# The last edge records of an adjacency scan stored from two queues, and the first attention opened on 24 of its 40 chunks

**Profile.** How to read it: one execution, slowest core, us unless ns; L and a number is a source line. 1 busy time by engine, 2 the same in 40 slices (tenths; PEclk the granted TensorE clock), 3 DMA queues, 4 the chain that set the end, 5 groups by cost and what they waited for, 6 DMA issues and landing times. The chain is left out here.

```text
span 1135.4 us, 15107 instructions
## 1 busy us (share of the span) xinstructions
PE 612.2 (54%) x3134; PEld 452.2 (40%) x3134; DVE 723.7 (64%) x1750; ACT 410.1 (36%) x935; POOL 477.7 (42%) x589
## 2 busy tenths in 40 slices
PE   0187666665114583298283385196787663096330
PEld 0065444443013342244262263174566442076330
DVE  2668999999925695797997544557534555512117
ACT  0279777773005212003284543044442003283000
POOL 1124445445554076008870047200037772077760
PEclk9998887776555595598696555556898777597555
DMA  6957798883252032001110011000133220000003
GB/s 254 427 195 266 308 357 347 337 346 122 53 125 72 5 81 70 1 1 31 39 34 1 3 26 48 19 2 25 54 110 87 79 76 23 2 2 2 2 0 148
DMA packets 41678, 118.73 MB, mean 105 GB/s; under 512 B 19446, under 2 KB 29148, under 8 KB 36324
## 3 DMA queue, kind: packets, MB, share of 16 engines
q1 hardware_dynamic: 17076, 79.02, 18.0%
q0 software_dynamic: 19168, 30.18, 9.4%
q10 hardware_dynamic: 5328, 8.39, 2.0%
HBM read 107.20 MB, written 15.71 MB: 108 GB/s over the span
## 5 line engine op out<-in xcount | busy, mean ns | idle before, releaser
L1038 POOL DMA_INDIRECT l_rows<-table,l_rec_next x80 | 105.6, 1320 | 95.6 <-PE bank L1314 72.2
L1575 POOL DMA_INDIRECT far_rows<-table,l_rec x64 | 65.2, 1018 | 139.1 <-issue 138.8
L1713 POOL DMA_INDIRECT far_rows<-table,l_rec x80 | 83.6, 1045 | 73.2 <-issue 73.2
L1505 DVE TENSOR_TENSOR acc<-acc,bank 128x264 f32 (+1 forms) x160 | 57.2, 358 | 31.7 <-PE bank L1314 24.7
L1038 POOL DMA_INDIRECT hbuf<-table,l_rec_next x48 | 49.3, 1027 | 57.3 <-PE bank L1314 38.4
L671 POOL DMA_DIRECT2D table<-row x32 | 18.1, 565 | 114.6 <-ACT row L455 65.8
L1607 PE MATMUL bank<-far_rows,l_place 128*128 128x256 f32 x128 | 44.7, 524 | 33.6 <-DVE acc L1652 18.7
L1810 DVE TENSOR_TENSOR l_masked<-l_hot,far_rows 128x128 f32<-128x128 f32 x20 | 5.1, 289 | 86.8 <-DMA far_rows<-table,l_rec 86.5
L1652 DVE TENSOR_TENSOR acc<-acc,bank 128x256 f32 x80 | 33.7, 421 | 41.5 <-issue 21.9
L567 PE MATMUL bank<-W0T,row 128*128 128x272 f32 x128 | 49.8, 526 | 11.6 <-ACT row L457 11.6
L1774 PE MATMUL bank<-l_masked,far_rows 128*128 128x32 f32 x160 | 31.0, 364 | 44.6 <-DVE l_masked L1810 44.6
(11 more groups left out here) (346 smaller groups left out, 1959.2 us busy)
## 6 DMA issues: line engine op xcount, KB each, us to landing
adj_rows<-in_adj_dram SPq DMA_DIRECT2D x12, 2048.0 KB, 11.8
hbuf<-in_adj_dram SPq DMA_DIRECT2D x8, 2048.0 KB, 10.8
acc<-in_adj_dram SPq DMA_DIRECT2D x8, 2048.0 KB, 12.7
gathered_rows<-in_adj_dram SPq DMA_DIRECT2D x4, 2048.0 KB, 7.8
table<-row POOLq DMA_DIRECT2D x32, 136.0 KB, 6.5
nT<-_L_gnn_neigh_turned_dram ACTq DMA_DIRECT2D x16, 256.0 KB, 12.9
x<-in_x_dram ACTq DMA_DIRECT2D x3, 1024.0 KB, 10.7
table<-far_rows SPq DMA_DIRECT2D x3, 1024.0 KB, 3.8
```

Source lines behind the costliest of these rows:

```text
L1038: self.nc.gpsimd.indirect_dma_start(self.chunks[c], None, self.table[:, :], bass.IndirectOffsetOnAxis(ap=self.rec[:, c, W_J:W_J + 1].bitca ...
L1505: nc.vector.tensor_tensor(mine, mine, bank_sum[c % 4][:, 0:hw], ALU.add).then_inc(q["merged"], 1)
L1575: nc.gpsimd.indirect_dma_start(G[j][:, u * D:(u + 1) * D], None, table[:, :], bass.IndirectOffsetOnAxis(ap=rec[:, u, W_J:W_J + 1].bitcast( ...
L1713: nc.gpsimd.indirect_dma_start(G[:, j * GROUP + u:j * GROUP + u + 1], None, table[:, :], bass.IndirectOffsetOnAxis(ap=rec[:, u, W_J:W_J + ...
```

**Starting point.**

| | before |
|---|---|
| median of 3 runs | 1134.61 us (1132.47 to 1136.10) |
| profiled execution: own time / span | 1137.01 us / 1135.4 us |
| busy: DVE / PE / POOL / ACT | 723.7 / 612.2 / 477.7 / 410.1 us |
| mean granted TensorE clock | 0.701 of full speed |

**Computes.**

```python
h = relu(layernorm(x)); x = x + gat(h, adj)          # 8 heads, masked softmax over neighbours
h = relu(layernorm(x)); x = x + attention(h, neigh, adj)
h = relu(layernorm(x)); x = x + mean_aggregation(h, adj)
h = relu(layernorm(x)); x = x + column_aggregation(h, adj)

def gat(x, adj):
    Wh = (x @ W.T).reshape(n, H, D)
    e = leaky_relu(s_dst[:, None, :] + s_src[None, :, :], 0.2)
    e = where((adj > 0)[:, :, None], e, NEG)
    attn = softmax(e, axis=1)
    h_prime = einsum('ijh,jhd->ihd', attn, Wh)
    ...                                              # batch norm, relu
```

**Change tried.** ScalarE issues the stores of the last quad, SyncE those of the quad before it and the blanks. The record buffers outlive the scan, and the waits for the landings move to the start of the attention. The scan holds 18 gathers instead of 24. In the first pass of the first attention VectorE, TensorE and ScalarE work on chunks 0 to 23 before they wait for the records of the other 16; TensorE's turn of the row numbers comes after six sets instead of ahead of them.

```diff
             @block.sync            # scan
-                    sp.wait_ge(q["begin_ready"], 1)
-                    ...
-                    for k, b in enumerate((B - 2, B - 1)):
-                        sp.wait_ge(q["record_ready"], b + 1)
-                        sp.sem_inc(m.tick, 1)
-                        for i in range(len(QUADS[b])):
-                            with sp.Fori(0, sp.snap(many[k * QUAD + i], min_val=1, max_val=CH)) as c:
-                                ...
-                                sp.dma_start(edges[:, bass.ds(at, 1), :], recs[b % 2][:, bass.ds(c + i * CH, 1), :]).then_inc(q["last_stored"], 16)
-                    ...
-                    sp.wait_ge(q["last_stored"], sp.snap(stored) * 16)
+                sp.wait_ge(q["begin_ready"], 1)
+                sp.wait_ge(q["record_ready"], B - 1)
+                sp.sem_inc(m.tick, 1)
+                sp.reg_mov(m.sp_last[1], 0)
+                store_last(sp, m, edges, 0, *m.sp_last)
+                sp.wait_ge(q["consts"], 2)
+                ...
+                    sp.dma_start(edges[:, bass.ds(at, QUAD * HALF), :], m.blank[:, :, :]).then_inc(m.last_in[0], 16)
             @block.scalar          # scan
+                act.wait_ge(q["record_ready"], B)
+                act.sem_inc(m.tick, 1)
+                act.reg_mov(m.act_last[1], 0)
+                store_last(act, m, edges, 1, *m.act_last)
             @block.gpsimd          # scan
-                    first_gathers(pool, m, g, 0, EARLY)
+                    first_gathers(pool, m, g, 0, IN_SCAN)
             @block.vector          # scan: where the stores of either quad begin
-                            s.done(nc.vector.tensor_reduce(begin[:, :], counted[:, :], AX.X, ALU.add))
+                            s.done(nc.vector.tensor_reduce(begin[:, 0:1], counted[:, :], AX.X, ALU.add))
+                            s.done(nc.vector.tensor_reduce(begin[:, 1:2], counted[:, QUAD:2 * QUAD], AX.X, ALU.add))
...
+IN_SCAN = 18
 EARLY = 24
+def store_last(eng, m, edges, k, at_chunk, stored, count):
+    b = len(QUADS) - 2 + k
+    eng.reg_load(at_chunk, m.last_begin[0:1, k:k + 1])
+    for i in range(len(QUADS[b])):
+        eng.reg_load(count, m.last_counts[b % 2][0:1, i:i + 1])
+        with eng.Fori(0, eng.snap(count, min_val=1, max_val=HALF)) as c:
+            at = eng.snap(at_chunk, min_val=0, max_val=MAX_CHUNKS - PAD)
+            eng.dma_start(edges[:, bass.ds(at, 1), :], m.last_recs[b % 2][:, bass.ds(c + i * HALF, 1), :]).then_inc(m.last_in[k], 16)
+            eng.reg_add(at_chunk, at_chunk, 1)
+            eng.reg_add(stored, stored, 1)
...
             @block.sync            # attend
                     if not folded:
+                        sp.wait_ge(m.last_in[0], sp.snap(m.sp_last[1]) * 16)
+                        sp.sem_inc(m.tick, 1)
+                        sp.wait_ge(m.last_done, 1)
                         g.load_first(sp, EARLY, PASS)
             @block.gpsimd          # attend
                     if not folded:
+                        first_gathers(pool, m, g, IN_SCAN, EARLY)
                         first_gathers(pool, m, g, EARLY, PASS)
             @block.scalar          # attend
+                    if not folded:
+                        act.wait_ge(m.last_in[1], act.snap(m.act_last[1]) * 16)
+                        act.sem_inc(m.last_done, 1)
...
+                        parted = first and not folded
+                        if not parted:
+                            keep_rows()
                         for i in range(sets):
+                            if parted and i == EARLY // GROUP:
+                                keep_rows()
             @block.tensor          # attend
+                        if opening:
+                            pe.wait_ge(g.rec_in, 32 if folded else 16)
+                            pe.sem_inc(m.tick, 1)
+                        if folded or not opening:
+                            rows_turned()
...
                             turns(0, 6)
+                            if opening:
+                                pe.wait_ge(g.rec_in, 32)
+                                pe.sem_inc(m.tick, 1)
+                                rows_turned()
                             scores_turned(0)
             @block.vector          # attend, first pass
+                        if parted:
+                            dve.wait_ge(g.rec_in, 16)
+                            s.done(nc.vector.tensor_copy(rec[:, 0:EARLY, :], g.rec[:, 0:EARLY, :]))
+                            s.wait()
+                            for i in range(early_sets):
+                                place_of(i)
                         dve.wait_ge(g.rec_in, it * 16 + 32)
                         dve.sem_inc(m.tick, 1)
-                        nc.vector.tensor_copy(rec[:, :, :], g.rec[:, :, :]).then_inc(q["copied"], 1)
+                        chunk0 = EARLY if parted else 0
+                        nc.vector.tensor_copy(rec[:, chunk0:PASS, :], g.rec[:, chunk0:PASS, :]).then_inc(q["copied"], 1)
...
+                        for i in range(early_sets, sets):
+                            place_of(i)
```

More of the change, by code:

```diff
@@ L300, in scan @@
              "h_ready", "x_turned", "x_copied", "product", "hid_ready", "tanh_ready", "natt_ready",
-             "row_ready", "row1_ready", "mean_ready", "summed", "begin_ready", "last_stored"]
+             "row_ready", "row1_ready", "mean_ready", "summed", "begin_ready"]
     q = {n: sem("scan_" + n) for n in names}
@@ L325, in scan @@
         chunk_no = sb("chunk_no", [P, QUAD])
-        nch = [sb(f"nch{i}", [P, QUAD], I32) for i in range(2)]
         rounds = [sb(f"rounds{i}", [1, QUAD], I32) for i in range(2)]
@@ L341, in scan @@
         picked = sb("picked", [P, QUAD * CH * SLOTS])
-        recs = [sb(f"rec{i}", [P, QUAD * CH, WORDS], I32) for i in range(2)]
-        blank = sb("blank", [P, QUAD * CH, WORDS], I32)
-        begin = sb("begin", [P, 1])
+        recs, blank, nch, begin_i = m.last_recs, m.blank, m.last_counts, m.last_begin
+        begin = sb("begin", [P, 3])
         counted = sb("counted", [P, 2 * QUAD])
-        begin_i = sb("begin_i", [P, 1], I32)
         x_left = sb("x_left", [P, 1])
@@ L390, in _ @@
                 g.load_first(sp, 0, EARLY)
-                with ExitStack() as rc:
-                    at_chunk, stored = (rc.enter_context(sp.register(f"scan_sp_{n}")) for n in ("at", "stored"))
-                    many = [rc.enter_context(sp.register(f"scan_sp_nch{i}")) for i in range(2 * QUAD)]
-                    sp.wait_ge(q["begin_ready"], 1)
-                    sp.sem_inc(m.tick, 1)
-                    sp.reg_load(at_chunk, begin_i[0:1, 0:1])
-                    sp.reg_mov(stored, 0)
-                    for k, b in enumerate((B - 2, B - 1)):
-                        for i in range(len(QUADS[b])):
-                            sp.reg_load(many[k * QUAD + i], nch[b % 2][0:1, i:i + 1])
-                    for k, b in enumerate((B - 2, B - 1)):
-                        sp.wait_ge(q["record_ready"], b + 1)
-                        sp.sem_inc(m.tick, 1)
-                        for i in range(len(QUADS[b])):
-                            with sp.Fori(0, sp.snap(many[k * QUAD + i], min_val=1, max_val=CH)) as c:
-                                at = sp.snap(at_chunk, min_val=0, max_val=MAX_CHUNKS - PAD)
-                                sp.dma_start(edges[:, bass.ds(at, 1), :], recs[b % 2][:, bass.ds(c + i * CH, 1), :]).then_inc(q["last_stored"], 16)
[L408 to L417, removed]
-                    sp.wait_ge(q["last_stored"], sp.snap(stored) * 16)
-                    sp.sem_inc(m.tick, 1)
@@ new lines, in _ @@
+                sp.wait_ge(q["begin_ready"], 1)
[5 more added lines that the diff above has]
+                sp.sem_inc(m.tick, 1)
+                sp.reg_load(m.sp_last[0], m.last_begin[0:1, 2:3])
+                for extra_chunks in range(0, SPARE, QUAD * HALF):
+                    if extra_chunks:
+                        sp.reg_add(m.sp_last[0], m.sp_last[0], QUAD * HALF)
+                    at = sp.snap(m.sp_last[0], min_val=0, max_val=MAX_CHUNKS - QUAD * HALF)
+                    sp.dma_start(edges[:, bass.ds(at, QUAD * HALF), :], m.blank[:, :, :]).then_inc(m.last_in[0], 16)
@@ L421, in _ @@
+                sp.reg_add(m.sp_last[1], m.sp_last[1], SPARE // (QUAD * HALF))
             @block.scalar
@@ L457, in rows_of @@
                     nc.scalar.activation(r1[:, :], ps[:, V0:V0 + ROW1], ACT.Copy).then_inc(q["row1_ready"], 1)
-                for g in range(3):
-                    load_neighbours(g)
+                for n in range(3):
+                    load_neighbours(n)
                 for u in range(LEAD):
@@ L713, in _ @@
                     s.done(nc.vector.memset(counted[:, :], 0.0))
+                    s.done(nc.vector.memset(begin[:, :], 0.0))
                     s.done(nc.vector.memset(info[:, :], 0.0))
@@ L892, in _ @@
                             s.wait()
```

(56 more changed lines are left out.)

**Effect.** The kernel needs nearly the same time, 0.4% less.

| | before | after |
|---|---|---|
| median | 1134.72 us (20 runs, 1131.47 to 1137.23) | 1130.56 us (20 runs, 1125.24 to 1133.20) |
| ratio, 95% interval | | 0.996 (0.9947 to 0.9973), or 3.1 to 6.0 us less |
| profiled execution: own time / span | 1137.01 / 1135.4 us | 1125.24 / 1123.6 us |
| busy: DVE / PE / POOL / ACT | 723.7 / 612.2 / 477.7 / 410.1 us | 724.5 / 608.9 / 476.7 / 411.2 us |

The profiled pair differs by 11.8 us, the medians by 4.2. The profiled execution after is the fastest of its 20, so the difference of spans is not the effect of the change; the stages have to be compared one by one.

A forecast was written before the change was run, and what follows sets the result against it. The prediction took SyncE's stores alone to end the scan at the handover. An earlier VectorE start (5.7 us) less the opening's cost (1.0) gave 4.7 us, hence 1130.0 us, range 1126.5 to 1134.5.

The forecast's parts named there:

- SyncE alone ends the scan there: Handover from adjacency scan to first attention: SyncE's 16 one-chunk stores and three blanks, until 326.67 us, alone end the scan.
- The store queues' ends: End of the scan after the change: ScalarE's eight stores end at an estimated 323.3 us, SyncE's stores and blanks near 320.
- I keep 4.1 of the 6.47 us: Between last blank and VectorE's start: of 6.47 us, 2.4 for landing leave the scan and 4.1 stay.
- The forecast start of 327.4 us: VectorE's start in the first attention after the change: near 327.4 us, a gain of 5.7 us.
- The opening's cost of 1.0 us: First attention up to flags: extra copy and wait add about 0.5 us, the later row turn perhaps another 0.5.
- The gathers as no bound in the attention: First attention: 22 gathers at 1.30 us end about 357 us, before the last group is first read near 364.
- The later passes only shift: Passes behind the first attention's opening: they only move in time, with no gain or loss of their own in the sum.
- the forecast 4.7: Sum for the whole change: 5.7 us gained at VectorE's start less 1.0 for the opening, or 4.7 us.

**Why the prediction was right on the time and wrong on what held the scan.**

**The main cause.** The scan ended when the later of two ends was reached, and the change moved both. GpSimd's last gather inside the scan, plus 6.0 to 6.8 us, was the later one in the kernel before: with 24 gathers it ended at 327.00 us and VectorE started the attention at 333.14. The last store's issue, plus 1.8 us (2.9 with the wait for its landing), was the other, reached 3.6 us earlier. Counted from VectorE's reduction of the chunk counts, the start came at 27.25 us in the kernel before. It came at 23.66 with 18 gathers alone, and at 19.47 with the whole change, in which ScalarE also stores the last quad. Either part undone loses the gain: the changed kernel with 24 gathers again started the attention at 26.85 us and took 2.4 us more than the kernel before (ratio 1.0021, 1.0007 to 1.0034), and with SyncE storing both quads it started at 25.41 and took the same time as before (1.0002, 0.9987 to 1.0018). Both of these still paid for the opening on 24 chunks. The 18 gathers alone, without it, kept 3.3 us (0.6 to 4.7).

**What bounds the kernel at the handover: missed.** The prediction held that "SyncE alone ends the scan there" and treated GpSimd's last gather at 327.00 as free, although its row ends no earlier than SyncE's last issue, 326.67. The experiments put the wait on GpSimd: with both store queues done by 323.82 and 24 gathers, VectorE still started at 333.91, 5.98 us behind the last gather. With 18 gathers and nothing else changed it started 3.6 us earlier. Here the row of the last indirect DMA ends 6 us before the barrier is passed. The Trainium skill, Perfetto Trace Analysis, section "DMA Instruction — SWDGE (GPSIMD)", says that the profiled end of such an instruction is when its descriptors are written, not when the data has moved. The rows here agree as far as they go: a row of 1.00 us, and 2.7 to 3.3 us until the gathered rows of the kernel before landed. What fills the rest of the 6 us no run here shows.

**The store queues' ends: right.** ScalarE's eight stores were put to end at 323.3 us and ended at 322.60; SyncE near 320 and ended at 320.36.

**"I keep 4.1 of the 6.47 us": wrong twice, with an end close to right.** The 6.47 us between the last blank and VectorE's start were read as landing plus barrier. Of them 3.6 us were idle time until GpSimd was through. Behind a store without the wait for its landing the start comes 1.80 to 1.82 us after the last issue, with the wait 2.90. So the wait, put at 2.4 us, is worth about 1.1 where a store holds the end. Putting it back into the changed kernel moved nothing (VectorE's start came 19.49 against 19.47 us behind the reduction): GpSimd held the end there until about as late as ScalarE's last issue plus 2.9 us. The forecast start of 327.4 us came at 325.20: the start moved by 7.9 us, not 5.7, or by 7.8 counted from the reduction.

**The opening's cost of 1.0 us: right in size.** From VectorE's start to its flags it took 17.96 us before and 18.97 after. With the opening on 24 chunks undone and the rest kept it took 18.14, and the kernel took 1128.41 us against 1136.97, ratio 0.9927 (0.9906 to 0.9948). The other 16 chunks' records had landed by the time VectorE asked, so there was nothing to hide: this half of the change costs 0.8 us by these two traces. Most of the cost lies in the turn of the rows, which VectorE now awaits for 1.35 us, where it was idle 0.70 before; the forecast had half of it there and half in the extra copy and wait.

**The gathers as no bound in the attention: right.** With 22 of them left for it, no wait for a gather appears ahead of the first scores.

**"The later passes only shift": missed.** The stage gives 6.8 us up to the flags, the medians 4.2, their interval 3.1 to 6.0. So about 2.6 us of the gain do not show at the end, and only a part of them is found. From the batch norm's mean to the start of VectorE's last instruction the two traces with the old program (the kernel before, and it with 18 gathers) take 588.33 and 588.23 us. The six with the changed scan or opening take 588.65 to 590.05 us, 589.43 on average, about 1.1 us more in the same work; the changed kernel itself takes 588.78, 0.45 us more. The difference is made up of small steps of both signs. One of them, kernel before and after, same view as above:

```profile
570.93 2.29 DVE L2011 TENSOR_TENSOR hbuf<-hbuf,a_offset 128x2048 f32<-128x2048 f32 x1 [0.23 <-DVE shift L177]
```

```profile
559.08 2.29 DVE L2048 TENSOR_TENSOR hbuf<-hbuf,a_offset 128x2048 f32<-128x2048 f32 x1 [0.59 <-DVE shift L177]
```

VectorE waits 0.59 instead of 0.23 us for the same result of its own. Why is open: no run isolated it, and the spread of the six, 1.4 us, is larger than the mean loss. The rest of the 2.6 us is open too. The batch norm between flags and mean varies by up to 4.7 us from trace to trace and lies ahead of these figures; how it is distributed over the 20 runs of either kernel is not known. The loss is also not the same in every kernel: with 15 gathers 7.5 us less up to the flags came out as 6.4 us less in time.

So the forecast time, 1130.0 us against 1130.56, was near by luck, because two errors met: the gain at the flags came out 2.1 us larger than the forecast 4.7, and 2.6 us of it did not reach the end.

**What to carry to other kernels.**

At a barrier, list the last work of every engine that must reach it, and count an indirect DMA on GpSimd as ending well behind its row; with two ends a few microseconds apart, moving the later one alone gains at most the distance between them (here 3.6 us), moving the earlier one alone gains next to nothing, and more takes both. Count the distance to the barrier from a mark in the same execution: here 2 us of jitter ahead of it would have made a wait that moved nothing look expensive. Before hiding a load behind a reordered opening, check whether the load still arrives late once the other half of the change is in.

**What the runs showed of the hardware that was not expected.**

- Between the end of GpSimd's last indirect DMA row and the start of VectorE behind the barrier lay 6.14 and 5.98 us with 24 gathers inside the scan, and 6.33, 6.52 and 6.78 us in the three kernels with 18 gathers and two store queues; why it differs is open. Behind the last issue of a hardware queue lay 1.80 and 1.82 us, or 2.90 with its landing waited for.
- The batch norm's fixed 66 matmuls were granted a mean clock of 0.83 to 1.00 from one profiled execution to another, and the stage took 28.60 us (the kernel before), 23.94 (after; with 15 gathers too), 25.37 and 25.4 (with the opening on 24 chunks undone; with 18 gathers alone), 26.78 and 28.5 to 28.6 us in the others. TensorE had multiplied at the end of the attention and then paused for 2.15 us before each. Such a stage puts 4.7 us into a single pair of profiles, more than the change's measured effect. The three kernels whose attention started latest (25.4 to 27.3 us behind the reduction of the chunk counts) had the three slowest; with one trace each, chance is not excluded. The Trainium skill, TensorE: Matmul & The Clock Gate, section "What's actually happening", has the clock switched between two levels by how busy the engine was; the rows agree in that the same eight matmuls took 3.75 us in one trace and 1.97 in another, and do not show what set the clock.
